# Turning and splitting x in the middle of an attention round, VectorE's extra work in pieces, and no filler products

**Profile.** How to read it: one execution, slowest core, us unless ns; L and a number is a source line. 1 busy time by engine, 2 the same in 40 slices (tenths; PEclk the granted TensorE clock), 3 DMA queues, 4 the chain that set the end, 5 groups by cost and what they waited for, 6 DMA issues and landing times.

```text
span 883.9 us, 17327 instructions
## 1 busy us (share of the span) xinstructions
PE 741.8 (84%) x4640; PEld 575.4 (65%) x4640; DVE 679.7 (77%) x1765; ACT 506.5 (57%) x1122; POOL 516.2 (58%) x519
## 2 busy tenths in 40 slices
PE   3698649999994399999999999899589999999940
PEld 3577538888883266666666667666477788888830
DVE  5878939999993467877787577674679899999925
ACT  2555438989894334454554445432256689898930
POOL 2777723666767317555665686576747036667670
PEclk9988969999998579999998789886589999999985
DMA  8011545556551400000000000000005255555519
GB/s 264 31 49 52 151 111 141 163 159 175 158 151 47 149 24 2 25 2 1 2 1 14 13 14 14 13 17 22 19 30 174 81 142 167 162 162 164 146 48 288
DMA packets 67706, 78.38 MB, mean 89 GB/s; under 512 B 9120, under 2 KB 49824, under 8 KB 67360
## 3 DMA queue, kind: packets, MB, share of 16 engines
q1 hardware_dynamic: 57664, 57.07, 23.2%
q0 software_dynamic: 9984, 20.60, 6.9%
HBM read 54.95 MB, written 28.00 MB: 94 GB/s over the span
## 4 chain that ended last, share of the span: by engine, by line
PE 65%; DVE 10%; POOL 8%; issue 7%; DMA 4%; ACT 3%; SPq 2%; POOLq 0%; DVEq 0%; ACTq 0%
PE m_bank L63 11%; PE m_bank L65 11%; PE m_bank L64 11%; PE r_score L970 6%; PE r_qk L1016 3%; PE m_bank L549 3%; PE r_out L982 3%; POOL y_rows L487 2%; POOL r_factor L900 2%; PE m_bank L540 2%; PE r_v L1145 1%; PE r_out L995 1%; DVE r_probs L1278 1%; PE r_out L986 1%; PE m_bank L226 1%
## 5 line engine op out<-in xcount | busy, mean ns | idle before, releaser
L487 POOL DMA_INDIRECT y_rows<-m_y,number x184 | 193.0, 1049 | 61.9 <-issue 61.3
L703 DVE TENSOR_TENSOR m_h_lo<-m_h,m_h_hi 128x512 fp32r<-128x512 f32 x248 | 171.2, 690 | 3.4
L619 ACT ACTIVATE m_h<-m_bank,bias_of 128x512 f32<-128x512 f32 x184 | 128.9, 700 | 40.1 <-PE m_bank L65 36.9
L693 DVE CAST m_h_hi<-m_h 128x512 fp32r<-128x512 f32 x248 | 110.4, 445 | 23.1 <-ACT m_h L619 21.5
L1278 DVE TENSOR_TENSOR r_probs<-r_score,r_mask 128x512 f32<-128x512 f32 x128 | 86.5, 687 | 38.6 <-PE r_score L970 37.4
L900 POOL TENSOR_TENSOR r_factor<-r_o_var,r_power 128x16 f32<-128x16 f32 x32 | 92.9, 2905 | 15.5 <-DVE r_o_var L1304 15.3
L324 POOL DMA_INDIRECT scattered<-late_rows,place x64 | 68.4, 1068 | 28.1 <-issue 18.9
L63 PE MATMUL m_bank<-m_x_hi,m_w_hi 128*128 128x512 f32 x184 | 80.4, 437 | 3.1 <-DVE m_x_lo L660 3.1
L324 POOL DMA_INDIRECT scattered<-rows,place x64 | 66.2, 1034 | 24.6 <-issue 17.0
L65 PE MATMUL m_bank<-m_h_hi,m_w_lo 128*128 128x512 f32 x184 | 73.1, 397 | 0.0
L619 ACT ACTIVATE m_h<-m_bank,sh_raw 128x512 f32<-128x512 f32 x64 | 44.0, 688 | 50.5 <-PE m_bank L65 50.5
(11 more groups left out here) (230 smaller groups left out, 1931.9 us busy)
## 6 DMA issues: line engine op xcount, KB each, us to landing
m_unit_rows<-scattered SPq DMA_DIRECT2D x46, 260.0 KB, 2.9
m_w_raw<-in_experts SPq DMA_DIRECT2D x46, 258.5 KB
m_w_raw<-in_experts SPq DMA_DIRECT2D x46, 256.0 KB, 2.6
scattered<-in_padding SPq DMA_DIRECT2D x16, 260.0 KB, 4.2
y_in<-y_rows SPq DMA_DIRECT2D x16, 256.0 KB, 3.6
last_y<-y_rows SPq DMA_DIRECT2D x8, 512.0 KB, 7.5
y_rows<-m_y,number POOLq DMA_INDIRECT x184
x<-in_x SPq DMA_DIRECT2D x4, 512.0 KB, 5.7
```

What stands on the lines that cost most here:

```text
L487: pool.indirect_dma_start(y_rows, bass.IndirectOffsetOnAxis(ap=number[p][:, j:j + 1], axis=0), c["y"][p][:, j, :], None).then_inc(s[f"y_se ...
L619: act.activation(c["h"][:, k, :], up_bank[k][:, :], ACT.Gelu_apprx_tanh, bias=bias).then_inc(s["gelu_done"], 1)
L693: dve.tensor_copy(c["h_hi"][:, p, k, :], c["h"][:, k, :]).then_inc(s["h_high"], 1)
L703: dve.tensor_tensor(c["h_lo"][:, p, k, :], c["h"][:, k, :], c["h_hi"][:, p, k, :].bitcast(F32), ALU.subtract).then_inc(s["h_split"], 1)
```

**Starting point.**

| what | value |
|---|---|
| median of 3 runs | 893.05 us (886.1 to 900.33) |
| the profiled execution | 885.74 us, span 883.9 us, mean granted clock 0.902 |
| busy over the span | TensorE 741.8 us (84%), VectorE 679.7 (77%), GpSimd 516.2 (58%), ScalarE 506.5 (57%) |
| the key transposes that open the rounds 1 to 16 (line 1051) | first at 310.4 us, last at 600.9 us |
| products with the identity (line 1016) | 72 instructions, 32.9 us busy |

**Computes.**

```
x = x + 0.5 * ffn(layernorm(x))      # mixture of experts: a shared one and the top 2 of 8, 128 -> 512 -> 128, gelu
x = x + attn(layernorm(x))           # retention, 16 heads, below
x = x + 0.5 * ffn(layernorm(x))      # the same ffn again

def attn(x):                         # key_dim 8, head_dim 16, per batch of 256 tokens
    q, k, v, g = x @ Wq + bq, (x @ Wk + bk) * scaling, x @ Wv + bv, x @ Wg + bg
    qr = q * cos + rotate_every_two(q) * sin;  kr = k * cos + rotate_every_two(k) * sin
    qk = einsum("bhsd,bhtd->bhst", qr, kr) * decay_mask
    qk = qk / clip(abs(qk.sum(-1)), 1.0, None)
    out = einsum("bhst,bhtd->bhsd", qk, v)
    out = (out - mean(out)) / sqrt(var(out) + 1e-5)          # per head
    return (silu(g) * out) @ Wo + bo
```

**Change tried.**

- `x_hi` and `x_lo` get two buffers each. The transpose of the next batch's x moves from the end of the round to between the scores of heads (0, 2) and the key projection; ScalarE's copy follows the gate, VectorE's split follows the rotated keys.
- The three products with the identity, and the wait before them, go. The round's first transpose waits for the output tile of the round before (`y_kept`) in their place.
- The transpose of the normalised heads moves ahead of the value projection.
- VectorE: the addition of the two experts' rows for a block goes to the round before, one ahead of `keep_values` and one behind it. The statistics are cut in two: the `bn_stats` instructions go to just before the first mask of the round, the small joining ones to behind the rotated queries. The choice of the second expert moves from the end of a round to the start of the next; gates and places of a quarter move from mid-round to behind the last mask. The scan over the keys moves ahead of the last mask.
- GpSimd: the batch's `row_scale` goes ahead of `scale(0)`, and in three rounds the late scatters go behind it.

The diff, cut to its core:

```diff
@@ -65,11 +65,15 @@
     return pe.matmul(out, w_lo, x_hi, start=False, stop=stop)
 
 
-def row_stats(dve, chain, x, m, tiles):
+def tile_stats(dve, chain, x, m, tiles):
 
     for tile in range(tiles.start, tiles.stop):
         last = dve.bn_stats(m["stats"][:, tile, :], x[:, tile, :])
     chain.then(last)
+
+
+def join_stats(dve, chain, m, tiles):
+
     even_mean, even_cv, odd_mean, odd_cv = (m["stats"][:, tiles, c] for c in (1, 2, 4, 5))
     minus_mean, var, diff = m["minus_mean"][:, tiles], m["var"][:, tiles], m["diff"][:, tiles]
     dve.tensor_tensor(diff, even_mean, odd_mean, ALU.subtract)
@@ -80,6 +84,12 @@
...
@@ -772,8 +782,8 @@
     return (like + 3) // 2 if like % 2 and like < 2 * BLOCKS - 4 else 0
 
 
-def long_round(like):
-    return block_in(like) > 0 or stats_block(like) is not None or choose_quarter(like) is not None
+def added_by_pool(j):
+    return 2 * j - 4 < 0
 
 
...
@@ -806,7 +816,7 @@
     route_bank = heads_bank[:, :, :].rearrange("p c n -> p (c n)")
 
     xn = [sb(f"xn{p}", [P, CH, D]) for p in range(2)]
-    x_hi, x_lo = sb("x_hi", [P, SEQ], F32R), sb("x_lo", [P, SEQ], F32R)
+    x_hi, x_lo = ([sb(f"x_{k}{p}", [P, SEQ], F32R) for p in range(2)] for k in ("hi", "lo"))
     q_part, q_turn = sb("q_part", [P, SEQ]), sb("q_turn", [P, SEQ])
     k_part, k_turn = sb("k_part", [P, SEQ]), sb("k_turn", [P, SEQ])
...
@@ -921,6 +931,13 @@
                                    o_bias[:, :].unsqueeze(1).to_broadcast([P, CH, D]), ALU.add
                                    ).then_inc(s["x_plus_done"], 1)
             scatters(like, 0)
+            j = block_in(like + 1)
+            if j and added_by_pool(j):
+                for batch in (2 * j, 2 * j + 1):
+                    pool.wait_ge(s[f"y_in{batch % Y_SLOTS}"], 16 * (batch // Y_SLOTS + 1))
+                own, slots = t["x"][:, block_tiles(j), :], slice(2 * j % Y_SLOTS, 2 * j % Y_SLOTS + 2)
+                pool.tensor_tensor(own, own, y_in[:, slots, :, 0, :].rearrange("p b t d -> p (b t) d"), ALU.add
+                                   ).then_inc(s["y_first"], 1)
             if like < BATCH:
                 pool.wait_ge(s["q_high"], b + 1)
...
@@ -933,16 +950,19 @@
                 wait_past(pool, s["k_turned"], b)
                 pool.tensor_tensor(sum_terms[:, :], q_all[p][:, :], key_sums[:, :], ALU.mult
                                    ).then_inc(s["sum_terms_done"], 1)
-            scatters(like, 1)
+            if place_quarter(like) is None:
+                scatters(like, 1)
             j = stats_block(like)
             if j is not None:
                 routing.scale(pool, block_tiles(j))
                 if j % 2:
                     routing.ids(pool, j // 2)
+            if block_in(like):
+                row_scale(pool, t, m, block_tiles(block_in(like)), block_in(like) + 1)
             if 1 <= like <= BATCH:
                 scale(0, 2 * b - 1)
-            if block_in(like):
-                row_scale(pool, t, m, block_tiles(block_in(like)), block_in(like) + 1)
+            if place_quarter(like) is not None:
+                scatters(like, 1)
 
         for b in range(BATCH + 2):
...
@@ -1010,12 +1030,6 @@
                                     t["ident"][:, :])
             last.then_inc(s["heads_turned"], 1)
 
-        def keep_awake(count):
-
-            for _ in range(count):
-                pe.matmul(qk_bank[:, :], t["ident"][:, :], mask[:, :, :].rearrange("p h n -> p (h n)"),
-                          start=True, stop=True, skip_group_check=True)
-
         def step(b, like):
             p, q = like % 2, (like + 1) % 2
...
                     cols = slice(c * P, c * P + P)
-                    last = three_passes(pe, v_bank[:, c, :], x_hi[:, cols], x_lo[:, cols], vg_hi[:, 0:2 * D],
+                    last = three_passes(pe, v_bank[:, c, :], x_hi[p][:, cols], x_lo[p][:, cols], vg_hi[:, 0:2 * D],
                                         vg_lo[:, 0:2 * D])
                 last.then_inc(s["v_done"], 1)
 
             if mid:
-                if long_round(like - 1):
-                    pe.wait_ge(s["parts_done"], 2 * b)
-                    keep_awake(3)
                 pe.wait_ge(s["keys_done"], b)
-                if new:
-                    pe.wait_ge(s["x_split"], b + 1)
-
+                pe.wait_ge(s["x_split"], b)
+                wait_past(pe, s["y_kept"], b - 2)
                 pe.wait_ge(s["sum_terms_done"], b)
                 pe.transpose(turn_bank[:, 0:P], keys[q][:, 0:P], t["ident"][:, :])
...
@@ -1076,15 +1086,20 @@
                 if turn_block(b) is not None:
                     pe.wait_ge(s["heads_kept"], (b - 1) * CH)
                     routing.turn(pe, turn_block(b), route_bank)
-                if place_quarter(b) is not None:
-                    pe.wait_ge(s["heads_kept"], (b - 1) * CH)
-                    routing.place(pe, place_quarter(b), route_bank)
+            if ahead:
+
+                if mid:
+                    pe.wait_ge(s["k_flat_done"], b)
+                    pe.wait_ge(s["sum_taken"], b)
+                else:
+                    pe.wait_ge(s["x_split"], b + 1)
+                turn_x(b + 1, q)
             if new:
 
...
@@ -1099,20 +1114,14 @@
                 pe.matmul(qk_bank[:, 0:HEADS * VD], k_flat[:, :], own_columns(values[q], slice(0, HEADS // 2)),
                           start=True, stop=True).then_inc(s["state_done"], 1)
                 score_pair(1, 2, b, q)
-            if new:
-                batch_values()
-            if mid:
-                turn_heads(0, b)
-
-                pe.wait_ge(s["state_kept"], b)
-                outputs(1, 0, b, q)
-                sum_squares(0, b)
-            if not mid and place_quarter(like) is not None:
-                pe.wait_ge(s["heads_kept"], (b - 1) * CH)
-                routing.place(pe, place_quarter(like), route_bank)
+                if place_quarter(b) is not None:
+                    pe.wait_ge(s["heads_kept"], (b - 1) * CH)
+                    routing.place(pe, place_quarter(b), route_bank)
             if old:
                 pe.wait_ge(s["normed_done"], b - 1)
-                if mid:
+                if ahead:
+                    pe.wait_ge(s["x_split"], b + 2)
+                elif mid:
                     pe.wait_ge(s["k_flat_done"], b)
                     pe.wait_ge(s["sum_taken"], b)
                 for k in range(CH * 2):
@@ -1120,18 +1129,19 @@
                                         normed[:, :, :].rearrange("p h v -> p (h v)")[:, k * P:k * P + P],
                                         t["ident"][:, :])
                 last.then_inc(s["y_turned"], 1)
+            if new:
+                batch_values()
+            if mid:
+                turn_heads(0, b)
+
+                pe.wait_ge(s["state_kept"], b)
+                outputs(1, 0, b, q)
+                sum_squares(0, b)
+            if not mid and place_quarter(like) is not None:
+                pe.wait_ge(s["heads_kept"], (b - 1) * CH)
+                routing.place(pe, place_quarter(like), route_bank)
             if mid:
                 outputs(1, 1, b, q).then_inc(s["out_done"], 1)
-            if ahead:
-
-                if old:
-                    pe.wait_ge(s["y_kept"], b - 1)
-                elif mid:
-                    pe.wait_ge(s["k_flat_done"], b)
-                    pe.wait_ge(s["sum_taken"], b)
-                else:
-                    pe.wait_ge(s["x_split"], b + 1)
-                turn_x(b + 1, q)
             if old:
 
...
                                       bias=m["shift"][:, tile:tile + 1], scale=m["rstd"][:, tile:tile + 1])
             last.then_inc(s["xn_done"], 1)
 
-        def high_x(b):
+        def high_x(b, p):
             act.wait_ge(s["x_turned"], b + 1)
-            wait_past(act, s["v_done"], b)
-            act.copy(x_hi[:, :], turn_bank[:, 0:SEQ]).then_inc(s["x_high"], 1)
+            wait_past(act, s["v_done"], b - 1)
+            act.copy(x_hi[p][:, :], turn_bank[:, 0:SEQ]).then_inc(s["x_high"], 1)
 
         normalise_batch(0, 0)
-        high_x(0)
+        high_x(0, 0)
...
@@ -1218,6 +1228,9 @@
                 routing.act_rows(act, rows_block(like - 1), 1, t["s"]["rows_second"])
             if like < BATCH:
                 gate(b, g_act[like % 3])
+            if like + 1 < BATCH:
+                high_x(b + 1, q)
+            if like < BATCH:
 
                 act.wait_ge(s["q_all_done"], b + 1)
...
@@ -1237,8 +1250,6 @@
                 keep_heads(0, b, q)
             if like + 2 < BATCH:
                 normalise_batch(b + 2, p)
-            if like + 1 < BATCH:
-                high_x(b + 1)
             if 1 <= like <= BATCH:
                 keep_out(1, b)
...
@@ -1246,28 +1257,36 @@
             step(b, b)
 
     def vector(dve, chain):
-        def take_rows(j):
-            tiles = block_tiles(j)
-            own, slots = t["x"][:, tiles, :], slice(2 * j % Y_SLOTS, 2 * j % Y_SLOTS + 2)
+        def add_first(j):
             for b in (2 * j, 2 * j + 1):
```

(119 more changed lines are left out.)

**After the run.** Run time went down by 3.1%.

The changed kernel takes 862.23 us (median of 4 runs, 859.13 to 865.23) against 896.69 us for the kernel before, measured beside it: a ratio of 0.9692, with a 95% interval of 0.959 to 0.9794. The profiled execution took 859.13 us, its span is 857.3 us.

A forecast was written before the change was run, and what follows sets the result against it. The prediction took TensorE as the fullest engine in the attention, busy 19.25 of 20 us, partly with fillers. Savings of 15 us in seven early rounds and 6 us in five later ones, 21 us, gave 872 us, between 859 and 887.

The forecast's parts named there:

- the price of the seam: At a round's start in the attention: 1.1 us a round from dropping fillers alone, up to 2.4 with x split mid-round.
- the course of the clock: In the attention: TensorE is granted a lower clock if masks come 2 us late in a dozen rounds; then about 897 us.
- Just dropping the fillers would give about 1.1 us a round: At the seam: without fillers TensorE still waits for x's low part, 381.41, against its next real instruction at 382.50.
- Up to 2.4 us a round can go, VectorE at 90% takes some of it back, 15 us in seven early rounds: Early attention rounds: x split mid-round frees up to 2.4 us, VectorE's mask waits return some; 2.2 us in seven rounds.
- The bound of 2.4 us: At the seam: the next round waits only for term sums and output tile, done by 380.1, instead of starting at 382.50.
- 1.2 us in five later rounds, for GpSimd's chain of powers is the next limit: Later attention rounds with scatters: GpSimd, busy 15.37 of 20 us, limits the gain to 1.2 us a round, 6 us.

**Why the prediction was right, and which of its steps were wrong.**

The time was forecast at 872 us, with a range of 859 to 887 us and faster by over 2% as the likeliest outcome; measured were 862.23 us and a ratio of 0.9692. The direction and the range held, the size less well: 21 us were forecast, and the medians differ by 34.5 us, the two profiled executions by 26.6 us, their attentions by 27.4 us. Behind the number the price of the seam (the start of a round, where TensorE waits for its inputs) and the course of the clock were both wrong. They pull opposite ways, and that the sum came out inside the range is partly luck.

**The main cause.** In the kernel before, VectorE split the next batch's x only behind its additions and statistics, and TensorE's next round waited for that split. Three filler products covered the wait in twelve rounds. With the fillers taken out and nothing else changed, the kernel took 927.74 us against 893.0: TensorE waited 30.5 us for the split (3.3 us in the kernel before), and its granted clock over the attention fell from 0.92 to 0.76. With the split then moved ahead of the extra work, one instruction, it took 877.28 us, a ratio of 0.9845 (0.9721 to 0.9969) to the kernel before. So the change gains because the split no longer waits behind the extra work; only that makes the fillers, 32.9 us of busy TensorE, removable. With the fillers put back into the changed kernel it took 881.66 us, a ratio of 0.9934 (0.9886 to 0.9983) to the kernel before: that is all that closing the seam gives while they stay.

The sum for each kernel, from the stretch of the attention in one trace each (that of "x turned at the end" is of a run of 863.39 us, where its fastest took 847.01): TensorE's busy time, less 32.9 us where fillers run, is what the same products took; 239.9 us in the kernel before (272.75 less 32.9).

| kernel | attention | TensorE busy | idle | same products, against before | clock |
|---|---|---|---|---|---|
| before | 290.6 | 272.75 | 17.9 | 0 | 0.92 |
| before, no fillers | 330.0 | 290.36 | 39.6 | +50.5 | 0.76 |
| the same, split ahead of the extra work | 282.8 | 258.77 | 24.0 | +18.9 | 0.86 |
| after | 263.2 | 246.31 | 16.9 | +6.5 | 0.88 |
| after, fillers back | 283.1 | 267.06 | 16.0 | -5.7 | 0.93 |
| after, x turned at the end | 266.3 | 249.85 | 16.5 | +10.0 | 0.88 |
| after, extra work at the end | 257.8 | 241.02 | 16.8 | +1.2 | 0.90 |

For the change: 32.9 us of fillers less, 1.0 us of idle less, 6.5 us more for the same products, 27.4 us in all. By halves: in rounds 1 to 8 the fillers' 19.2 us and 5.3 us of idle time went and the same products took 2.7 us longer, 21.8 us less; in rounds 9 to 15 the fillers' 13.7 us went, but the same products took 3.5 us and the idle time 4.4 us more, so 5.8 us less.

**"Just dropping the fillers would give about 1.1 us a round": failed.** It made the kernel 4.5% slower. The step was worked out from one seam, a round with statistics, where the split ended at 381.41. In the rounds with additions VectorE's work ahead of it is longer: at the next seam the next round began 3.44 us behind the start of the fillers (400.95 less 397.51) and not 2.57. The step also priced the fillers at their length alone, while they also kept TensorE busy; without them 3.28 us of idle time were followed by a stretch at a clock of 0.64.

On this the Trainium skill, "TensorE: Matmul & The Clock Gate", section "What's actually happening", says that a throttled clock is the default and that activity lifts it. The trace agrees: 1.00 up to the idle stretch, 0.64 behind it.

**"Up to 2.4 us a round can go, VectorE at 90% takes some of it back, 15 us in seven early rounds": mis-sized.** The seven early rounds that had fillers (1 and 3 to 8) gave 21.0 us (131.9 to 110.9). In rounds 3, 4, 5 and 7, at full clock in both traces, the length went from 18.3 us to 14.6 on average, 3.7 us less: 2.8 us of busy time and 0.9 us of idle time. The bound of 2.4 us took the term sums, GpSimd's input to the round's first products, to end where they did before, at 380.11 us, behind the start of the fillers. But the change also moves the scan over the keys ahead of the last mask, so they ended at 378.29 us, 2.3 us ahead of the next key transpose, and the whole of the fillers could go. The bound was also read from a seam with 2.57 us between the start of the fillers and the next key transpose, where rounds 3, 5 and 7 have 3.44. With only the split moved ahead and no fillers these three took 15.4 to 15.6 us, after the whole change 14.5 to 14.6. VectorE was busy 37.70 of 41 us there (92%) and still took nothing back: TensorE was busy 39.76 of the 41, and its waits for the masks went from 10.1 to 6.4 us over the attention. A share of 92% didn't bind. VectorE had waits to fill: for TensorE's scores it waited 31.5 us over the attention before and 7.2 us after.

The largest single share of the early gain, 6.3 us, is round 1 (20.1 to 13.9 us), and part of it is chance. Its clock was 0.75 before and 0.88 after, and with the fillers put back, at 0.73, the round took 16.7 us before its fillers even began.

**What took part of it back: the clock.** The forecast let it fall only if masks came late. It fell with masks in time. In round 6 TensorE waited 0.82 us for a copy by ScalarE, and from 391 us the clock stood at 0.50. The first row is TensorE's, the other two are stretches (length, busy time of PE, PEld, DVE, ACT and POOL, granted clock, DMA share, GB/s):

```profile
389.17 1.06 PE L236 MATMUL r_heads<-router_w,x_t_all 128*128 128x8 f32 x8 [0.82 <-ACT x_t_all L230]
```

```profile
389.00:390.00 1.00, 0.83 (x8) 0.83 (x8) 0.07 (x1) 0.12 (x1) 0.00 (x0) 1.00 0.00 0
...
391.00:392.00 1.00, 1.00 (x4) 0.35 (x3) 1.00 (x4) 0.58 (x3) 0.10 (x1) 0.50 0.00 0
```

Rounds 6 and 8 took 19.3 us each, at a mean clock of 0.82, against 19.1 and 19.4 before at 1.00, and gave nothing. The kernel before waits as long for the same copy and keeps its clock:

```profile
409.34 1.06 PE L226 MATMUL r_heads<-router_w,x_t_all 128*128 128x8 f32 x8 [0.84 <-ACT x_t_all L220]
```

Why the clock falls behind this wait in one kernel and not in the other stays open.

**"1.2 us in five later rounds, for GpSimd's chain of powers is the next limit": the sum came out by luck, and the reason failed.** Rounds 9 to 15 together gave just under 6 us where 6 were forecast. But the five of them that had fillers (9 to 12 and 14) gave 9.3 us, and the two that had none (13 and 15), for which nothing was forecast, lost 3.6 us. And the powers of GpSimd stood waiting themselves (changed kernel, 300 to 620 us):

```profile
POOL r_factor L910 <- DVE r_o_var L1323: 42.8, 21, 4.9
```

VectorE's multiplication, which uses the powers, waited for them once, 3.0 us at 597.46 us, behind the last round counted here. What held the late rounds was in part the clock, 0.84 instead of 0.88, and in part new idle time of TensorE. In four of them VectorE's multiplication took 2.35 to 2.45 us instead of 0.68, beside instructions of GpSimd, and TensorE waited 4.1 us for it in all. With GpSimd's first scatters moved behind its low parts it took 0.68 again, and two of the four rounds went from 17.6 us to 14.5 and 14.4.

**What was not needed.** Either half of the change closes the seam. With x turned at the end again, but the extra work in pieces, the kernel took 864.52 us (four runs from 847.01 to 872.38); with the extra work in one piece at the end again, but x turned in mid-round, 850.94 us. Whether the second is better than the whole change (ratios 0.9519, from 0.9352 to 0.9687, and 0.9692, from 0.959 to 0.9794) stays open: the intervals overlap. The moves of the transposes of the normalised heads and of GpSimd's `row_scale` were not tested by themselves.

**What to carry to other kernels.**

A filler covers a wait; before pricing its removal, find what the wait behind it is, in the longest of the rounds and not in one. Then look at what the engine that ends the wait does just ahead of it: one instruction moved ahead of 2 to 4 us of less urgent work was worth about 50 us here, in the kernel without fillers. Close the gap first and take the filler out second, and compare both the busy time of the same products and the granted clock.

**What the runs showed of the hardware.**

- With the fillers taken out of the kernel before, 32.9 us, TensorE had ten waits of 1.4 to 3.3 us for the split within the attention. Its idle time there grew by 21.7 us, and the same products took 50.5 us longer, at a mean clock of 0.76 instead of 0.92. The loss by the clock was larger than the waits.
- A denser stream of products didn't hold the clock up: TensorE was busy 97% of 339 to 380 us in the kernel after, and the clock fell at 391 us, behind 0.82 us of idle time. The kernel before, with its fillers, had waits of up to 0.9 us for the same copy and stood at 1.00 from 340 to 460 us. What makes the difference stays open.
- A VectorE multiplication of two operands in SBUF took 2.37 us beside a scatter and two elementwise instructions of GpSimd, where eleven of its sixteen instances took 0.68 us (four took 2.35 to 2.45, one 1.20). It started at 484.35, while a scatter ran, and ended at 486.72, some 0.6 us behind the last of the three (486.16). The Trainium skill, "SBUF — State Buffer", section "SBUF: two separate sides", says that the two engines share a pair of ports by an exclusive lock, which whoever starts first holds for the whole instruction. The trace agrees for the multiplication: it ends the time of one such multiplication behind GpSimd's last instruction. VectorE's addition for the keys just ahead (484.02, 0.42 us), which also reads two operands in SBUF, ran at its usual length beside the scatter, so which of GpSimd's three instructions held the multiplication is not shown.
